# A four-stage block: the first two seams go tile by tile, and the turns that hold TensorE's clock move to the end of the stage before

### What is the reference?

```
# x is 2 x 512 tokens x 256 features, fp32; norm(x) = (x - mean) / sqrt(var + 1e-5) over the features
x = x + norm(time_mixing(norm(x)))        # stage 1: a recurrence over tokens, gate, output projection
x = x + norm(expert_choice(norm(x)))      # stage 2: router softmax, top 64 tokens of each of 16 experts
x = x + norm(delta_attention(norm(x)))    # stage 3: projections, convolution, chunked delta rule
x = x + norm(expert_mixture(norm(x)))     # stage 4: shared and routed hidden units
```

### What does the change do?

The last parts of stages 1 and 2 now make the outer-normed tile on ScalarE, one tile at a time, and VectorE adds it into x and takes the next norm's statistics of that tile at once; in stage 1 this holds for tiles 4 to 7, and tiles 0 to 3 get their statistics behind the first outer norm. The aggregates of the next norm stand at the end of the stage. Stages 2 and 3 then open with the square root, and ScalarE makes half of the normed tiles ahead of the rest of its program, VectorE the other half. The warm turns at the start of stages 2 and 3 are gone. Instead 40 stand at the end of stage 1, and 16 and 36 in stage 2, ahead of and behind the gate sums. The third seam calls the same helpers with the same work. Semaphores are shared, and their counts moved.

```diff
--- before.py
+++ after.py
@@ -246,6 +248,31 @@
         self.gather_stats().then_inc(self.var_ready, 1)
         self.inverse_std(dve, link)
         return self.normalize(src, dst, ready)
+
+    def shift_by_mean(self, tiles=slice(0, NT)):
+
+        return self.nc.vector.scalar_tensor_tensor(self.shift[:, tiles], self.mv[:, tiles, 0], -1.0, self.inv[:, tiles],
+                                                   ALU.mult, ALU.mult)
+
+    def affine(self, src, dst, t):
+        return self.nc.scalar.activation(dst[:, t], src[:, t], ACT.Identity, bias=self.shift[:, t:t + 1],
+                                         scale=self.inv[:, t:t + 1])
+
+    def head_on_act(self, act, eps, src, dst, tiles):
+
+        self.heads += 1
+        self.nc.scalar.activation(self.std[:], self.mv[:, :, 1], ACT.Sqrt, bias=eps).then_inc(self.std_ready, 1)
+        act.wait_ge(self.sem("head_inverse"), self.heads)
+        for t in tiles:
+            self.affine(src, dst, t).then_inc(self.sem("head_on_act"), 1)
+
+    def head_on_dve(self, dve, link):
+        self.inverse_std(dve, link)
+        self.shift_by_mean().then_inc(self.sem("head_inverse"), 1)
+
+    def normalize_tile(self, src, dst, t):
+        return self.nc.vector.tensor_scalar(dst[:, t, :], src[:, t, :], self.mv[:, t, 0:1], self.inv[:, t:t + 1],
+                                            ALU.subtract, ALU.mult)
 
     def tile_stats(self, src, t):
         return self.nc.vector.bn_stats(self.stats[:, t, :], src[:, t, :])
...
@@ -429,6 +459,8 @@
                                                     r[:, c, b, (t % TB) * P:(t % TB + 1) * P], w_t[:, OUT, c, :],
                                                     start=c == 0, stop=c == C - 1)
                         last.then_inc(rw_proj, 1)
+                for n in range(STAY_WARM):
+                    nc.tensor.transpose(ps[:, 4, 0:P], core.ident[:], core.ident[:])
 
             @block.scalar
             def _(act):
...
@@ -515,6 +547,9 @@
                 invert(1)
                 root(5, 0)
                 root(6, 1)
+                act.wait_ge(tail_inverse, 1)
+                for t in tiles_of[1]:
+                    norm.affine(xn, xl, t).then_inc(tail_normed, 1)
 
             @block.vector
             def _(dve):
...
@@ -653,9 +688,18 @@
                 ratio(1)
                 residual(0)
                 gated(1)
-                outer_norm(0)
+                link(outer_norm(0))
+                for t in tiles_of[0]:
+                    after.tile_stats(x, t)
                 residual(1)
-                link(outer_norm(1))
+                inverse(norm.inv, 6, 1)
+                norm.shift_by_mean(half_of[1]).then_inc(tail_inverse, 1)
+                for t in tiles_of[1]:
+                    dve.wait_ge(tail_normed, t - TB + 1)
+                    link(V.tensor_tensor(x[:, t], x[:, t], xl[:, t], ALU.add))
+                    last = after.tile_stats(x, t)
+                link(last)
+                link(after.gather_stats())
 
 
 class AttentionPlaces:
...
@@ -727,11 +772,9 @@
             def _(pe):
                 pe.wait_ge(core.w_in, core.w_in_total)
 
-
-                for n in range(WARM_UP):
-                    nc.tensor.transpose(ps[:, 7, 0:P], core.ident[:], core.ident[:])
-                pe.wait_ge(xf_ready, NT)
                 for b in range(B):
+                    pe.wait_ge(xf_ready, (b + 1) * TB // 2)
+                    pe.wait_ge(sem("head_on_act"), (b + 1) * TB // 2)
                     for c in range(C):
                         for t in range(TB):
                             last = nc.tensor.transpose(ps[:, 2 * b + c, t * P:(t + 1) * P],
...
@@ -757,18 +800,22 @@
                     for i, tile in enumerate(group):
                         last = nc.tensor.transpose(ps[:, 3 + n % TURN_BANKS, i * P:(i + 1) * P], tile, core.ident[:])
                     last.then_inc(w_turned, 1)
+                for n in range(STAY_WARM[0]):
+                    nc.tensor.transpose(ps[:, 2, 0:P], core.ident[:], core.ident[:])
                 pe.wait_ge(chosen_ready, 1)
                 for t in range(NT):
                     last = nc.tensor.matmul(ps[:, 2, t:t + 1], chosen[:, t * P:(t + 1) * P], core.ones[0:E, 0:1],
                                             start=True, stop=True)
                 last.then_inc(g_done, 1)
+                for n in range(STAY_WARM[1]):
+                    nc.tensor.transpose(ps[:, 0, 0:P], core.ident[:], core.ident[:])
 
             @block.scalar
             def _(act):
+                after.head_on_act(act, core.ln_eps[:], x, xf, range(1, NT, 2))
                 act.wait_ge(core.w_in, core.w_in_total)
                 for to, source in projections(0):
                     nc.scalar.copy(to, source).then_inc(w_hi_kept, 1)
-                norm.on_act(act, core.ln_eps[:])
                 for b in range(B):
                     for c in range(C):
                         act.wait_ge(xf_turned, 2 * b + c + 1)
...
@@ -780,12 +827,17 @@
                     nc.scalar.copy(four_tiles(group), ps[:, 3 + n % TURN_BANKS, :]
                                    .rearrange("p (j i f) -> p j i f", j=2, i=2)).then_inc(w_replaced, 1)
                 norm.on_act(act, core.ln_eps[:])
+                act.wait_ge(sem("tail_inverse"), 2)
+                for t in range(NT):
+                    norm.affine(z, xf, t).then_inc(sem("tail_normed"), 1)
 
             @block.vector
             def _(dve):
                 V = nc.vector
                 link = chain(dve, sem("dve_order"), core.dve_count)
-                norm.on_dve(dve, link, x, xf, ready=xf_ready)
+                after.head_on_dve(dve, link)
+                for t in range(0, NT, 2):
+                    after.normalize_tile(x, xf, t).then_inc(xf_ready, 1)
                 dve.wait_ge(w_hi_kept, 2)
                 for (to, source), (high, _) in zip(projections(1), projections(0)):
                     V.tensor_tensor(to, source, high, ALU.subtract)
...
@@ -823,8 +875,13 @@
                 V.tensor_tensor(norm.mv[:, :, 1], norm.mv[:, :, 1], g[:], ALU.mult).then_inc(norm.var_ready, 1)
                 norm.inverse_std(dve, link)
                 link(V.tensor_tensor(norm.inv[:], norm.inv[:], g[:], ALU.mult))
-                link(norm.normalize(z, xf))
-                link(V.tensor_tensor(x[:], x[:], xf[:], ALU.add))
+                norm.shift_by_mean().then_inc(sem("tail_inverse"), 1)
+                for t in range(NT):
+                    dve.wait_ge(sem("tail_normed"), TB + t + 1)
+                    link(V.tensor_tensor(x[:, t], x[:, t], xf[:, t], ALU.add))
+                    last = after.tile_stats(x, t)
+                link(last)
+                link(after.gather_stats())
 
 
 def delta_attention(core, ins, places):
...
@@ -939,10 +995,9 @@
 
                 @block.tensor
                 def _(pe):
-                    for n in range(WARM_UP):
-                        nc.tensor.transpose(ps[:, 0, 0:P], ident[:], ident[:])
                     def turn_x(j):
-                        pe.wait_ge(xa_ready, B * (j + 1))
+                        pe.wait_ge(xa_ready, j + 1)
+                        pe.wait_ge(sem("head_on_act"), NT // 2 + j + 1)
                         for c in range(C):
                             for b in range(B):
                                 at = (c * B + b) * P
...
@@ -1061,7 +1116,7 @@
                 @block.scalar
                 def _(act):
                     a = nc.scalar.activation
-                    norm.on_act(act, core.ln_eps[:])
+                    core.norm_after.head_on_act(act, core.ln_eps[:], x, xa, range(TB, NT))
                     for j in range(TB):
                         act.wait_ge(x_turned, j + 1)
                         nc.scalar.copy(x_places[:, HI, :, :, j], ps[:, X_BANK + j, :].rearrange("p (c b i) -> p c b i", c=C, b=B)) \
...
@@ -1133,16 +1188,10 @@
                 def _(dve):
                     V = nc.vector
                     link = chain(dve, sem("dve_order"), core.dve_count)
-                    for t in range(NT):
-                        last = norm.tile_stats(x, t)
-                    link(last)
-                    norm.gather_stats().then_inc(norm.var_ready, 1)
-                    norm.inverse_std(dve, link)
+                    core.norm_after.head_on_dve(dve, link)
 
                     def normalize(j):
-                        for t in (j, TB + j):
-                            V.tensor_scalar(xa[:, t, :], x[:, t, :], norm.mv[:, t, 0:1], norm.inv[:, t:t + 1],
-                                            ALU.subtract, ALU.mult).then_inc(xa_ready, 1)
+                        core.norm_after.normalize_tile(x, xa, j).then_inc(xa_ready, 1)
 
                     def keep_low(j):
                         dve.wait_ge(x_hi, j + 1)
```

More of the change, by code:

```diff
@@ L230, in __init__ @@
         self.inv = sb(name + "_inverse_std", [P, NT])
+        self.shift = sb(name + "_shift", [P, NT])
+        self.sem, self.heads = core.sem, 0
```

(30 more changed lines are left out.)

### What did one profiled run look like?

The page is one execution under the profiler, slowest core; times in us unless marked ns, Lnnn a source line. Parts: engine busy times, 40 slices in busy tenths (PEclk is TensorE's granted clock), DMA queues, the critical chain, the costliest instruction groups (busy, mean ns, idle before and its releaser), DMA issues. The chain is left out here.

```text
span 501.9 us, 9887 instructions
## 1 busy us (share of the span) xinstructions
PE 365.4 (73%) x4080; PEld 290.2 (58%) x4080; DVE 316.1 (63%) x634; ACT 234.0 (47%) x411; POOL 111.4 (22%) x125
## 2 busy tenths in 40 slices
PE   1999655792379976524128899836999999999990
PEld 1544445581367766513017555625888888888880
DVE  4899978689663655799994467785684211311126
ACT  2889601264025776474423457637845322222230
POOL 4492000000000001500006500000233665335640
PEclk9999875978589999855558969985999999999996
DMA  7200005900000000000000000000013400000002
GB/s 225 63 2 1 0 0 162 340 2 1 0 0 3 1 3 3 2 1 0 1 0 3 4 3 4 3 1 1 1 47 140 151 1 1 1 2 0 1 1 84
DMA packets 12488, 15.80 MB, mean 31 GB/s; under 512 B 2046, under 2 KB 10644, under 8 KB 12444
## 3 DMA queue, kind: packets, MB, share of 16 engines
q1 hardware_dynamic: 12444, 15.18, 9.2%
HBM read 14.09 MB, written 1.08 MB: 30 GB/s over the span
## 5 line engine op out<-in xcount | busy, mean ns | idle before, releaser
L2108 DVE TENSOR_TENSOR third<-third,ps 128x512 f32<-128x512 f32 x32 | 22.0, 687 | 85.7 <-PE ps L1919 78.8
L2040 POOL TENSOR_TENSOR hidden_r<-third,hidden_r 128x512 fp32r<-128x512 f32 x31 | 41.5, 1340 | 139.9 <-ACT hidden_r L1992 139.9
L1935 PEld LDWEIGHTS ps<-down_r,hidden_r 128*128 128x128 f32 x384 | 50.1, 189 | 3.2 <-POOL hidden_r L2040 0.9
L1935 PE MATMUL ps<-down_r,hidden_r 128*128 128x256 f32 x384 | 51.3, 284 | 0.7 <-POOL hidden_r L2040 0.7
L1919 PE MATMUL ps<-xm_r,gate_r 128*128 128x512 f32 x192 | 50.6, 399 | 0.0
L1919 PE MATMUL ps<-xm_r,up_r 128*128 128x512 f32 x192 | 49.2, 392 | 0.0
L1992 ACT CAST hidden_r<-third 128x512 fp32r<-128x512 f32 x32 | 19.9, 620 | 61.2 <-PE ps L1935 61.2
L1919 PEld LDWEIGHTS ps<-xm_r,up_r 128*128 128x128 f32 x192 | 36.0, 188 | 8.1
L1919 PEld LDWEIGHTS ps<-xm_r,gate_r 128*128 128x128 f32 x192 | 34.7, 191 | 6.2 <-issue 0.2
L1319 PE MATMUL ps<-ident,area 128*128 128x128 f32 x32 | 8.4, 413 | 40.4 <-DVE area L1645 40.4
L935 POOL TENSOR_SCALAR keys_by_head<-k_t,own_fourth 128x512 f32<-128x512 f32 x4 | 3.9, 984 | 151.2 <-ACT k_t L1078 151.2
(11 more groups left out here) (291 smaller groups left out, 816.6 us busy)
## 6 DMA issues: line engine op xcount, KB each, us to landing
stored<-share_dram SPq DMA_DIRECT2D x8, 512.0 KB, 5.2
stored<-in_L_ffn_sw_dram SPq DMA_DIRECT2D x3, 1024.0 KB
stored<-in_L_ffn_w_dram SPq DMA_DIRECT2D x1, 2048.0 KB
x<-L_attn_hidden_state_dram SPq DMA_DIRECT2D x4, 256.0 KB, 3.7
out_dram<-x SPq DMA_DIRECT2D x4, 256.0 KB, 2.4
w_nat<-in_L_attn_Wk_dram SPq DMA_DIRECT2D x1, 256.0 KB, 3.2
w_nat<-in_L_attn_Wv_dram SPq DMA_DIRECT2D x1, 256.0 KB, 3.5
w_nat<-in_L_attn_Wr_dram SPq DMA_DIRECT2D x1, 256.0 KB, 4.3
```

The costliest lines, as they stand in the source:

```text
L1935: last = nc.tensor.matmul(ps[:, t // 2, t % 2 * D:(t % 2 + 1) * D], hidden_r[:, n % 2, hp, t * P:(t + 1) * P], down_r[:, wp, a, :], start= ...
L2040: nc.gpsimd.tensor_tensor(hidden_r[:, n % 2, LO, :], hidden[:, n % 4, :], hidden_r[:, n % 2, HI, :], ALU.subtract).then_inc(hidden_lo, 1)
L2108: V.tensor_tensor(hidden[:, n % 4, :], gated[:, n % 2, :], ps[:, 4 + 2 * (n % 2) + 1, :], ALU.mult) \
```

### How fast was the old version?

| what | us |
|---|---|
| median of 3 runs (lowest, highest) | 506.6 (505.51, 509.3) |
| the profiled execution's own time, its span | 503.61, 501.9 |
| busy in the span: TensorE, VectorE, ScalarE | 365.4, 316.1, 234.0 |
| mean granted clock of TensorE, share of full | 0.862 |
| stage 1's last output matmuls end; last add starts | 74.06; 78.69 |
| first seam: statistics of x start; normed rows start; turns of them start | 80.46; 84.46; 87.19 |
| first score matmul (L744) starts | 89.99 |
| weight turns of stage 4 (L758) | 103.0 to 115.6 |
| gate sums (L762) start; last variance ready | 126.25; 130.4 |
| second seam: outer norm and add; statistics start; first normed tile starts | 131.23 to 136.23; 136.76; 140.76 |
| first projection matmul (L965) starts | 143.71 |
| 20 warm turns inside stage 1 (L423), from the first's start to the last's | 61.3 to 63.4 |

### What did the forecast say?

At both seams a chain of VectorE and ScalarE steps sets the end, TensorE waits, and only its clock matters there. 506.6 - 1.0 + 0.8 + 1.6 = 508.0 us, likeliest put at 507.6, range 503.4 to 510.6.

### Did it help?

Slower: a run takes 0.67% more time than it did.

The changed kernel took 509.76 us (median of 19 runs, 506.28 to 515.77), the kernel before 505.51 us in the same comparison (503.62 to 509.3). The ratio of the two is 1.0067, with a 95% interval of 1.0043 to 1.0092: slower by 0.7%. The profiled execution took 509.34 us, its span is 507.6 us, and the mean granted clock is 0.869 (before 0.862).

A forecast was written before the change was run, and what follows sets the result against it.

The forecast's parts named there:

- The main cause it named: Openings of stages 2 and 3: TensorE at half clock, about 0.8 us lost at the scores, 1.6 at the first projections.
- First seam, tile by tile: Stage 1 into 2: normed rows whole about 2 us earlier, ScalarE's casts in the way, score matmuls 1.0 us earlier.
- Second seam, near 0: Stage 2 into 3: under 1 us saved by VectorE, taken back by ScalarE's four tiles ahead of its first high-part copy.
- Half clock at the scores: Opening of stage 2: turns end near 78.5, rows come near 84.4, so the clock falls; about 0.8 us lost.
- Half clock at the projections: Opening of stage 3: turns end near 135, rows come near 141, so the clock falls; about 1.6 us lost.
- Moved turns too early to help: Stage 2: the sixteen turns ahead of the gate sums end 6 us too early to help; no time given.

### Why was the prediction right, and where its terms were off?

The prediction was 507.6 us, no real change with a lean to slower, for a kernel that went from 505.51 to 509.76 us (1.0067, 1.0043 to 1.0092). Direction and range held, the size did not: its terms added up to 1.4 us, where the medians lie 4.25 us apart and the two profiled spans 5.7. That the range held was in part luck. In the profiles the two openings lost 5.0 us where 2.4 were forecast, the rest of stage 3 lost 2.9 that nobody forecast, and 1.9 came back in stage 4, which nobody forecast either.

The main cause it named was that TensorE would open stages 2 and 3 at half clock, since the warm turns moved ahead of the seams end 5 to 6 us before the rows come. The trace shows that it did: the granted clock fell from 0.92 to 0.68 over the scores (84 to 100 us) and from 1.00 to 0.68 over the first projections (142 to 158 us), and these two stretches lost 1.5 and 3.5 us. With TensorE kept at identity turns up to its first score and projection matmuls, the kernel took 505.77 us, 1.0000 of the kernel before, where the changed kernel beside it on the same chip stood at 1.0083.

The Trainium skill, TensorE: Matmul & The Clock Gate, section What's actually happening, says that "the default state is throttled, and activity releases the throttle". The trace agrees: 12 projection matmuls took 4.21 us behind a wait of TensorE, and 2.38 us where turns had filled it.

In the old seams the opening turns are worth more than forecast: with them left out and nothing else changed, the kernel took 511.82 us, 1.0123. The tile by tile seams are worth more too: with turns in neither, they are 1.3% faster than the old ones, where 1.0 us was forecast, and 2 us of that lie in stage 4.

Half clock at the openings isn't enough to make the changed kernel slower than the kernel before. With all its turns left out it took 506.65 us, 0.9992 (0.9965 to 1.0019), as fast as the kernel before, though the profiled execution had the half clock at both openings (4.21 us for the first pass of projections). Nor does the loss go only with full clock: with turns added at the second seam alone the kernel took 505.31 us, 0.9981, and that pass still took 3.83 us. The main cause of the 0.7% that was measured is the moved turns, all 92 of them together: with them the kernel stood at 1.0067 and 1.0083, without them at 0.9992. This is the step that the prediction had wrong: it took them for useless but harmless and gave them no term.

Why the moved turns cost this stays open. With the 40 of stage 1 alone the kernel stood at 1.0003, with the 16 and 36 of stage 2 alone at 1.0012; like the kernel without turns, these had only the kernel before beside them on their chip, and not the changed kernel. The profiles show 1.2 us of the some 4, at the end of stage 3's first block. For the rest they are poor witnesses, as only one or two executions of each kernel were profiled and single executions of one kernel spread over 3.6 to 9.5 us. Of the changed kernel's 19 executions, the eight with a mean granted clock of 0.862 or more took 506.28 to 509.76 us and the eleven with 0.859 or less took 507.73 to 515.77; the profiled one had the highest of all, 0.869. The profiled one of the kernel without turns had 0.835, near the low end of its 0.832 to 0.847. So the profiles show the first at its best clock and the second near its worst. That more turns, up to the first matmuls at the second seam or at both, remove the loss is shown (0.9981, 0.9982 and 1.0000), and so is that leaving all turns out removes it too (0.9992).

Term by term, in the profiled executions:

- First seam, tile by tile, 1.0 us saved: measured 0.8. The normed rows came 2 us earlier, and ScalarE's weight casts (1.57 us), no longer hidden under the statistics, took most of it back.
- Second seam, near 0: measured 0.1 us longer (17.57 against 17.46 from gate sums to first projection). Eight pairs of add and statistic at 0.8 us cost what the whole-width instructions and the statistics did.
- Half clock at the scores, 0.8 us: measured 1.5. The 32 score matmuls took 9.94 us instead of 7.62, and 0.8 of this came back behind them, where the eight turns of the probabilities ran at full clock (1.04 us instead of 1.88).
- Half clock at the projections, 1.6 us: measured 3.5, the larger miss of the two clock terms. The first pass of 12 matmuls alone lost 1.8 (2.39 to 4.21 us). The prediction had nothing for the second pass, which ran at half clock too (2.38 to 3.92 us). TensorE stands 2.07 us for VectorE's rows ahead of it, but it does so in the kernel before as well (2.06), where the clock held. With the clock held through the first pass it fell all the same ahead of the second (3.93 us). Why it holds in one and not in the other wasn't found.
- Moved turns too early to help: the 16 ahead of the gate sums ended 6.4 us before them, and the sums took 3.57 us before and after. The 36 behind the sums ended at 137.1 us, not near 135, and TensorE still stood 5.1 us.
- Not foreseen: 1.2 us at the end of stage 3's first block, where the clock now falls once more (0.83 from 198 to 208 us), 1.7 us over the rest of stage 3, whose place was not found, and 1.9 us won back in stage 4.

### What carries over to other kernels?

Turns that are to keep TensorE's clock have to reach up to the matmuls they are for: count the wait that is left, from the last turn to the first matmul. Turns that end too early aren't sure to be free: 92 of them cost 0.7 to 0.8% here. When work is moved from one engine's idle time to the head of another's program, price what it now pushes back, as the 1.6 us of casts did here. And measure the helper without its help: the plain version without turns (0.9992) was as good as the one with turns far better placed (1.0000).

### What did the runs show of the hardware?

- The 1.2 us at the end of stage 3's first block come in whole or not at all. 64 small matmuls took 1.96 us there in four profiled executions (two of the changed kernel, one each of the old seams with the moved turns and without turns) and 1.16 us in the other seven. TensorE waits 3.23 or 3.24 us shortly before them in all, and in the four the clock fell ahead of them. How far the kernel had come when it got there doesn't sort them: they start at 203.84 and 203.10 us in the changed kernel, slow, and at 203.36 without turns, quick. What does is the time since the clock last rose: in the four it had risen 38.50 to 38.64 us before the matmuls that select beta start (194.25 us in the changed kernel), in the six other kernels with tile by tile seams 38.17 to 38.41, in the kernel before 48.41. The likely reading, which no run isolated, is that a shift of a tenth of a microsecond against the clock's own changes decides whether it falls, so that a change costs or wins a microsecond 60 us behind its own place.
- Stage 4's dense matmuls ran 1.3% quicker after a change that leaves their work alone (151.1 to 149.2 us busy for 768), at a granted clock of 1.00 in both. Stage 4 took 152.3 to 152.9 us in all profiled kernels with the tile by tile seams and 154.3 to 154.5 in the three with the old ones, whatever their turns. The new code also drops two small SBUF tiles and adds others, so tiles lie elsewhere; whether that is the reason wasn't tried.
